# Metaformer layer: the spreading matmuls of the second pass read 128 rows instead of 2

## What was changed

The weights `ones2` of the spread get 128 rows, of which 2 to 127 are zeros; the moving rows 2 to 127 of both root buffers are set to zeros by one DMA each from a block of zeros, once. The spread then contracts over 128 rows. The arena shrinks by 928 elements per partition. The rare second run of the recurrence keeps two rows.

```diff
-        ARENA = 47060
+        ARENA = 46132
...
-        ones2 = sb("ones2", [2, 128], F16)
+        ones2 = sb("ones2", [128, 128], F16)
+        blank = sb("blank", [128, TN], F16)
...
+            def pad_group_rstd(q):
+
+                sp.dma_start(rg[q][2:128].rearrange("p b s t -> p (b s t)").rearrange("p (n t) -> p n t", t=TN),
+                             blank[2:128, :].unsqueeze(1).broadcast_to([126, GROUP * TOK // TN, TN])).then_inc(s_pad, 16)
+
...
             load_group_rstd(0)
+            pad_group_rstd(0)
 
             sp.wait_ge(s_passa, 1)
             load_group_rstd(1)
+            pad_group_rstd(1)
             load_group_tokens(1)
...
-            dve.memset(ones2[:, :], -1.0 / RSCALE).then_inc(s_fixed, 1)
+            dve.memset(ones2[:, :], 0.0).then_inc(s_fixed, 1)
+            dve.memset(blank[:, :], 0.0).then_inc(s_fixed, 1)
...
+            dve.memset(ones2[0:2, :], -1.0 / RSCALE).then_inc(s_fixed, 1)
...
                 if (n % BPG, h) == (0, 0):
                     pe.wait_ge(s_rg[q % 2], 16 * (q // 2 + 1))
+                    pe.wait_ge(s_pad, 16 * min(q + 1, 2))
                 at_least(pe, s_xr, CHAINS * (n - 2) + h + 1)
                 pe.matmul(rcbank[n % 2][h][:, 0:BT * COLS], ones2[:, :],
-                          rg[q % 2][0:2, IPC * h:IPC * (h + 1), :, t0:t0 + BT].rearrange("p b s t -> p (b s) t"),
+                          rg[q % 2][:, IPC * h:IPC * (h + 1), :, t0:t0 + BT].rearrange("p b s t -> p (b s) t"),
                           start=True, stop=True).then_inc(s_rc, 1)
```

More of the change, by code:

```diff
@@ L302, in metaformer_layer @@
         s_rg = [sem(f"group_rstd_loaded{i}") for i in range(2)]
+        s_pad = sem("rstd_rows_padded")
         s_rc = sem("rstd_block_spread")
@@ L667, in _ @@
             dve.memset(less[:, :], -1.5).then_inc(s_fixed, 1)
-            dve.wait_ge(s_fixed, 10)
+            dve.wait_ge(s_fixed, 11)
+            dve.memset(ones2[0:2, :], -1.0 / RSCALE).then_inc(s_fixed, 1)
             dve.memset(sel_one[:, 31:32], 1.0 / C).then_inc(s_fixed, 1)
@@ L1013, in spread_block @@
                     pe.wait_ge(s_rg[q % 2], 16 * (q // 2 + 1))
+                    pe.wait_ge(s_pad, 16 * min(q + 1, 2))
                 at_least(pe, s_xr, CHAINS * (n - 2) + h + 1)
                 pe.matmul(rcbank[n % 2][h][:, 0:BT * COLS], ones2[:, :],
-                          rg[q % 2][0:2, IPC * h:IPC * (h + 1), :, t0:t0 + BT].rearrange("p b s t -> p (b s) t"),
+                          rg[q % 2][:, IPC * h:IPC * (h + 1), :, t0:t0 + BT].rearrange("p b s t -> p (b s) t"),
                           start=True, stop=True).then_inc(s_rc, 1)
-            pe.wait_ge(s_fixed, 13)
+            pe.wait_ge(s_fixed, 15)
             for j in range(TICKS):
@@ L1088, in _ @@
                     at_least(pe, s_one_xr, n)
-                    pe.matmul(banks[1][:, 0:OWN * FB], ones2[:, :], one_rg[0:2, :, t0:t0 + FB],
+                    pe.matmul(banks[1][:, 0:OWN * FB], ones2[0:2, :], one_rg[0:2, :, t0:t0 + FB],
                               start=True, stop=True).then_inc(s_one_rc, 1)
```

## What the kernel has to compute

```python
x = x + conv(_ln_c(x), conv_W)                 # layer norm over channels, banded 3-tap convolution
t = tokens(x)                                  # (128, 3136, 128)
r = _ln_t(t)
Wx = r @ W.T; Wx = batchnorm(Wx, gamma, beta)  # mean and variance over all images and tokens
y_t = sigmoid(Wx_t + y_(t-1) @ V.T)            # recurrence over the 3136 tokens of an image
t = t + y
```

## Baseline

| what | value |
|---|---|
| time, median of 3 | 2825.67 us (2824.45 to 2825.72) |
| the profiled execution's own time | 2839.9 us |
| its span (slowest core, core 4) | 2837.8 us |
| spans of the cores | 2821.1 to 2837.8 us |
| mean granted TensorE clock of the cores | 0.969 to 0.981 |
| TensorE busy over the span | 92% |
| VectorE, ScalarE, GpSimd busy | 82%, 70%, 77% |
| DMA of the first group's tokens issued, core 4 | 2417.5 us |
| DMA of the first group's roots issued, core 4 | 2421.3 us |
| median time to landing of such a token load | 23.1 us |

### One profiled run, no edit

How to read it: one execution, slowest core, us unless ns; L and a number is a source line. 1 busy time by engine, 2 the same in 40 slices (tenths; PEclk the granted TensorE clock), 3 DMA queues, 4 the chain that set the end, 5 groups by cost and what they waited for, 6 DMA issues and landing times.

```text
span 2837.8 us, 51386 instructions; the slowest of 8 cores (2821.1 to 2837.8 us)
## 1 busy us (share of the span) xinstructions
PE 2597.8 (92%) x18284; PEld 1043.1 (37%) x18284; DVE 2341.1 (82%) x3492; ACT 1977.2 (70%) x3856; POOL 2198.4 (77%) x1657
## 2 busy tenths in 40 slices
PE   4999999999999999999999999999999999799996
PEld 1333333333333333333333333333333333366664
DVE  4577767888888888888888888888888889888885
ACT  3666566777777777777777777777777776466664
POOL 5577767888888888888888888888888886544444
PEclk8999988999999999999999999999999999899998
DMA  8988866666666666667766766667666652415522
GB/s 203 261 225 224 243 172 178 182 182 181 167 180 180 173 177 181 178 171 180 177 177 181 182 178 177 173 180 182 182 182 182 182 158 74 139 45 183 183 92 92
DMA packets 65095, 492.33 MB, mean 173 GB/s; under 512 B 7836, under 2 KB 9024, under 8 KB 42816
## 3 DMA queue, kind: packets, MB, share of 16 engines
q1 hardware_dynamic: 64840, 488.98, 63.5%
HBM read 437.27 MB, written 51.69 MB: 172 GB/s over the span
## 4 chain that ended last, share of the span: by engine, by line
PE 59%; POOL 16%; ACT 10%; issue 9%; DVE 3%; DMA 1%; SPq 1%; POOLq 0%; ACTq 0%; DVEq 0%
PE banks L922 17%; PE banks L937 13%; PE banks L956 9%; PE banks L1060 6%; POOL arena L510 4%; POOL arena L338 3%; PE banks L909 3%; PE banks L1044 3%; POOL arena L341 3%; PE banks L970 3%; POOL arena L515 2%; ACT arena L587 2%; POOL arena L504 2%; PE banks L1015 2%; POOL rstd L494 1%
## 5 line engine op out<-in xcount | busy, mean ns | idle before, releaser
L510 POOL TENSOR_TENSOR arena<-arena 128x896 f16<-128x896 f32 x448 | 856.6, 1912 | 21.0 <-ACT arena L606 20.7
L922 PE MATMUL banks<-arena,cw_all 64*128 64x448 f16 x7056 | 765.1, 360 | 43.3 <-DVE arena L740 43.3
L338 POOL TENSOR_TENSOR arena<-arena 128x448 f32<-128x448 f32 x440 | 501.3, 1139 | 354.4 <-ACT arena L575 348.1
L937 PE MATMUL banks<-arena,wc_h 128*128 128x448 f16 x1792 | 500.9, 362 | 37.8 <-POOL arena L510 36.5
L757 DVE BATCH_NORM_STATS2 arena<-banks 128x6 f32<-128x448 f32 x896 | 517.5, 618 | 5.1 <-PE banks L937 4.8
L732 DVE TENSOR_TENSOR arena<-banks,arena 128x448 f16<-128x448 f32 x448 | 278.9, 623 | 293.6 <-ACT arena L600 290.7
L341 POOL TENSOR_TENSOR arena<-arena 128x448 f32<-128x448 f32 x440 | 500.9, 1139 | 0.0
L922 PEld LDWEIGHTS banks<-arena,cw_all 64*128 64x128 f16 x7056 | 335.0, 95 | 449.7 <-issue 203.0
L740 DVE TENSOR_TENSOR arena<-arena,banks 128x896 f32<-128x896 f32 x448 | 482.6, 1077 | 7.2 <-PE banks L922 5.8
L748 DVE TENSOR_TENSOR arena<-arena,banks 128x896 f32<-128x896 f32 x448 | 482.1, 1076 | 2.6 <-PE banks L909 0.4
L572 ACT ACTIVATE arena<-arena 128x448 f32<-128x448 f32 x448 | 255.8, 571 | 326.9 <-PE banks L957 306.4
(11 more groups left out here) (128 smaller groups left out, 3313.7 us busy)
## 6 DMA issues: line engine op xcount, KB each, us to landing
arena<-x SPq DMA_DIRECT2D x248, 784.0 KB, 9.6
arena<-x SPq DMA_DIRECT2D x64, 1792.0 KB, 8.6
arena<-x SPq DMA_DIRECT2D x64, 1344.0 KB, 8.8
x_dram<-arena SPq DMA_DIRECT2D x8, 3136.0 KB, 16.5
arena<-x_dram SPq DMA_DIRECT2D x4, 6272.0 KB, 23.1
out_x<-arena SPq DMA_DIRECT2D x4, 6272.0 KB, 20.2
arena<-x SPq DMA_DIRECT2D x8, 448.0 KB, 13.7
arena<-x SPq DMA_DIRECT2D x8, 224.0 KB, 9.3
```

Of the source, the lines that this page charges most:

```text
L338: eng.tensor_tensor(sq_low[:, t.n % 2], sq_low[:, t.n % 2], sq_up, ALU.add).then_inc(s_q, 1)
L510: pool.tensor_tensor(ul[:, t.n % 3], xs[:, t.pair % XSLOTS, :, TN * t.g:TN * (t.g + 1)], uh[:, t.n % 3], ALU.subtract).then_inc(s_ul, 1)
L922: return pe.matmul(dst, w[half, tap, :], xhl[half, t.n % XHSLOTS, a, :, tap:tap + width], start=first, stop=last)
L937: last = pe.matmul(zbank[i][:, 0:TN], w[:, :], v, start=(k == 0), stop=(k == 2))
```

## Measured

Change in run time: +1.0%.

The kernel after takes 2854.89 us (median of 4 runs, 2854.02 to 2855.52) against 2825.69 us before (4 runs, 2824.45 to 2825.80). The ratio is 1.0104, with a 95% interval of 1.0087 to 1.0122: slower by 29 us. The profiled execution of after took 2854.82 us, with a span of 2852.7 us on its slowest core, core 1.

What follows compares the result with a forecast made beforehand. The prediction took TensorE to bound the second pass. From 2825.7 us it took off 31 us for faster spreads and added 1 us for padding, giving 2796 us, range 2785 to 2813 us.

Steps and rivals of the forecast that it cites:

- TensorE set the pace before: Second pass, 2600 to 2700 us: TensorE busy for 99.69 of 100 us, so it sets the pace.
- no clock was to be won: Second pass: TensorE's granted clock is already 1.00, 2.4 GHz, so nothing can be gained there.
- a step with two spreads cost 0.50 us more than one with two projections: Second-pass block: 1.42 against 0.92 us, put down to switching the array from 128 rows to 2 and back.
- this was worth 39 us at most: Second pass: blocks fall from 4.18 to 3.68 us, over the 78 blocks with spreads between their steps.
- the padding might cost 1 us: First group: 3.2 MB of zeros must land before the first spread; some 1 us may be lost.
- VectorE, busy for 3.58 us a block, would fit into 3.78 us: Second pass: VectorE 97% busy at 3.68 us, so waits make blocks about 3.78 us, 31 us gained in all.
- scattered reads of the roots: Rival at the spreads: these reads cause the excess and stay; padding delays the first spread some 8 us; 2834 us; slower 0.06.

## Afterwards

### Why the prediction was wrong

Spans below are of cores at a mean clock of 0.977 or more: 2818 to 2825 us before the change, 2848 to 2853 us after it. A block is four steps of the recurrence, and there are 80.

**That TensorE set the pace before, and that no clock was to be won: right, but for three early blocks of each later group, which took 3.2 us.** The granted clock was 1.00 between 2500 and 2700 us before and after. With GpSimd's adds left out of the kernel before, which relieves VectorE, the block stayed at 4.17 us and the cores took 2815 to 2820 us.

**That a step with two spreads cost 0.50 us more than one with two projections because TensorE switched between 128 and 2 rows, and that this would go: right.** The step fell from 1.42 us to 0.93 us, and a block in the first group's warm-up, before the adds begin, from 4.17 us to 3.68 us. Before, the 2-row weights were loaded only 0.41 us after the start of the product in front, together with their matmul; with 128 rows the load begins after 0.20 us, while that product still runs. The traces show that the load comes later with 2 rows, and not why.

**That this was worth 39 us at most: near, but in part by luck.** With the adds left out of the kernel after, the cores took 2780 to 2785 us, 39 us less than before. About 4 us of this come with leaving out the adds alone, which leaves 35 us for the spreads. The sum took 0.50 us for each of 78 blocks. Measured with the adds left out, the later blocks of a group fell from 4.17 us to 3.74 us, which is 0.43 us, and in the second to fourth group three of the first blocks took 3.2 us already in the kernel before, and again after the change, so they had nothing to give.

**That the padding might cost 1 us: no such cost shows, and it was harmless.** With the padding alone and 2-row spreads the cores took 2819 to 2824 us, as before.

**That VectorE, busy for 3.58 us a block, would fit into 3.78 us: this step failed.** It took the busy time of one pace for the work at any pace, and put the wait between VectorE and GpSimd at nothing. VectorE's casts and subtractions and GpSimd's adds all read SBUF, and where they overlapped they stretched, the extra time counting as busy: two casts took 0.67 us with no add beside them. Before the change VectorE waited 0.64 us a block for the spreads, and each block's casts began 0.34 us before the adds ended: two casts took 0.90 us. At the faster pace this wait is gone and the casts begin 0.5 us after the adds do: they take 2.60 us. VectorE's block is then 1.53 us of products, 2.52 us to the end of the casts and 1.08 us of subtractions, 5.13 us in all. TensorE's projections wait for it, the recurrence and so the next adds follow the projections, and each block meets the next in the same position: the blocks repeat at 5.11 to 5.14 us to the end of each group.

**That, if slower, it would be because the step's excess came from scattered reads of the roots and stayed, with a late padding (2834 us): wrong too.** Neither showed: the reads were kept and the excess went, and the first spread started 1.3 us later than before.

**The main cause, stated outright: the faster spreads made VectorE's float16 casts run into GpSimd's adds, and this contention cost more than the spreads gave.** Over the second pass the casts took 135.0 us instead of 65.1 us, and the projections waited 61.8 us instead of 1.9 us. Two runs show it: with the adds nearly removed the kernel after fell from 2848 to 2853 us on its cores to 2780 to 2785 us; and with all work kept but VectorE's product put in PSUM, and its casts and subtractions reordered to write without gaps, so that the casts read no SBUF and the subtractions only one operand of it, to 2786 to 2790 us, with blocks of 3.7 us and GpSimd's adds at their full 2.70 us a pair beside them. About 27 us of the contention is timing alone: with the adds held back until the subtractions are done, the casts took 1.85 us, the block 4.41 us, and the cores 2821 to 2826 us.

The Trainium skill, "SBUF — State Buffer", § Who interferes with whom, states that a VectorE instruction with at most one SBUF input and outside the 2-port modes does not contend with GpSimd. The runs agree: with the product in PSUM, casts took 0.615 us and subtractions 0.613 us on average, and the adds 1.365 us, while in the kernel after they took 0.885, 0.688 and 1.472 us. The Trainium skill calls the sharing an exclusive lock there; a pair of casts that ended 0.25 us after the adds did (2606.28 against 2606.03 us) fits that, though no run here isolates a single pair.

### What to carry to other kernels

Before speeding up one engine, look at how the others overlap at the new pace: a busy share measured at the old pace holds only as long as the same operations meet. Where operations of VectorE and GpSimd stretch each other, add up the time of both, not of VectorE alone: here 2.7 us of adds and 1.75 us of casts and subtractions a block, 4.45 us, do not fit into 3.68 us; with the adds held back until the subtractions were done the block took 4.41 us. The products, which took one input from PSUM, did not count in this sum. Moving the product to PSUM, in an order that leaves the output without gaps, removed the contention here, and with it the faster spreads came to a gain of about 34 us.

### What the runs showed of the hardware that was not expected

- While VectorE waited 0.64 us a block, its casts fell at the end of GpSimd's adds. Without this wait the block went from 4.17 us to 5.13 us, although with the adds left out it took 3.68 to 3.74 us. Timing was part of it: with the adds held back it took 4.41 us.
- Order of output: a cast of 128x448 from PSUM to float16 took 2.28 us when it wrote two bytes at gaps of 224 bytes, and 0.615 us when it wrote without gaps and read PSUM at gaps of 16 bytes instead. The float32 product took 0.92 us with gaps of 448 bytes in its output and 0.62 us without; its output moved from SBUF to PSUM with this, and no run changes one of the two alone.
- In the form whose casts wrote with gaps, TensorE waited long for them in each block, and the granted clock was 0.70 to 0.76 over stretches of 100 us, a mean of its two levels, 1.2 and 2.4 GHz. In one block TensorE idled for 2.96 us at a granted clock of 1.00, began again at 2608.72 us, and the clock fell to 0.50 from 2609.8 to 2613 us; it was at 1.00 again from 2613.5 us, when TensorE had stopped once more. In the kernel after it was 1.00 from 2500 to 2800 us.
